# A graph attention layer: the node phase as a pipeline of two-block units inside the edge loop

### Which function is being tuned?

```python
q = x @ Wq + bq;  k = x @ Wk + bk;  v = x @ Wv + bv;  e = edge_attr @ We
k_e = k[src] + e;  v_e = v[src] + e
a = exp(sum_d(q[dst] * k_e) / sqrt(16) - max)        # per edge and head
out = segment_sum(a * v_e, dst) / segment_sum(a, dst)
x_r = x @ Wskip + bskip
beta = sigmoid(concat[out, x_r, out - x_r] @ Wbeta)
out = beta * x_r + (1 - beta) * out
out = x + relu(layernorm(out) * gamma + beta_ln)
return layernorm(x + out)                            # without weights
```

### What was edited?

The node phase is cut into 49 units of two blocks, each carried through 17 stages. `plan()` sets, from the expected spread of destinations, in which step of the edge loop each stage of each unit is done; a unit starts when its rows' sums should be stored. Two more units hold the 392 first rows: they are corrected as before, but then run through the node stages themselves and are scattered into the result instead of the sums. After the 196 steps the remaining stages are drained in 28 further steps. The reciprocal square root moves from GpSimd's power to ScalarE's logarithm and exponential, the scale and shift of the first normalization to ScalarE on transposed rows (TensorE transposes there and back, adding 2·x by a doubled identity), and GpSimd's three node operations go away. The logits keep only four pairs, in a ring. The general path gets a node loop of its own.

```diff
+IN_LOOP = (0, 1, 1, 1, 2, 1, 1, 1, 1, 1, 2, 1, 2, 1, 1, 1, 2)
+BEHIND = (0, 1, 1, 1, 1, 1, 1, 1, 1, 1, 1, 1, 1, 1, 1, 1, 2)
+STEPS = PAIRS + 28
+def plan():
+    at, ready = {}, []
+    p0 = 0
+    for u in range(ALL_UNITS):
+        if u < UNITS:
+            done = PAIRS * math.sqrt(min(1.0, (u + 1) * UW / N_NODES))
+            p0 = max(p0 + 1, math.ceil(done + 5.2))
+            if p0 < PAIRS + 4:
+                p0 += p0 % 2
+            ready.append(min(GROUPS, 2 * p0 - 8))
+        else:
+            p0 += 1
+        step = p0
+        for stage, near, far in zip(STAGES, IN_LOOP, BEHIND):
+            step += near if step + near <= PAIRS else far
+            at.setdefault(stage, {}).setdefault(step, []).append(u)
...
 # SyncE, in each step
+                    for u in due("xr", q):
+                        if u < UNITS:
+                            load_unit(u)
+                    for u in due("out", q):
+                        if u < UNITS:
+                            store_unit(u)
...
 # GpSimd
-                pool.wait_ge(put_ok, 1)
-                pool.wait_ge(fix_ok, FK)
-                for k in range(FK):
-                    pool.indirect_dma_start(
-                        out=sum_tab[:, :], out_offset=bass.IndirectOffsetOnAxis(ap=put_i[:, k:k + 1], axis=0),
-                        in_=base[:, k, :], in_offset=None, bounds_check=ROWS - 1, oob_is_err=False,
-                    ).then_inc(fix_st, 16)
...
+                for p in range(2):
+                    pool.wait_ge(rows_out[p], 16 * ((UNITS + 1 - p) // 2))
+                for k in range(FK):
+                    u = UNITS + k // 2
+                    if k % 2 == 0:
+                        pool.wait_ge(norm_ok, u + 1)
+                    pool.indirect_dma_start(
+                        out=out[:, :], out_offset=bass.IndirectOffsetOnAxis(ap=put_i[:, k:k + 1], axis=0),
+                        in_=u_row[0:FP, u % 4, k % 2, :], in_offset=None, bounds_check=OUT_BLOCKS * P - 1, oob_is_err=False,
+                    ).then_inc(spot_out, 16)
...
 # TensorE, before the sums of a pair's first group (project) and second group (turn, turn_back)
+                for k in range(2):
+                    pe.matmul(xr_to[0:m, k, :], u_xt[:, u % 8, k, 0:m], wskip[:, :], start=True, stop=False)
+                    mm = pe.matmul(xr_to[0:m, k, :], ones_f[:, 0:m], skip_row[:, :], start=False, stop=True)
...
+                    mm = pe.transpose(turn_to[:, k, 0:m], u_mix[0:m, u % 3, k, :], ident[0:m, 0:m])
...
+                    pe.matmul(to[0:m, k, :], u_bent[:, u % 3, k, 0:m], ident[:, :], start=True, stop=False)
+                    mm = pe.matmul(to[0:m, k, :], u_xt[:, u % 8, k, 0:m], ident2, start=False, stop=True)
...
 # ScalarE: see, bend, fetch_rows after the sums of a step; the rest before the weights' exponentials
+            def inverse(u, which):
+                act.activation(u_log[0:m, which, u % 8, :], u_mv[0:m, which, s:s + 2, 1], ACT.Ln, bias=eps_b[0:m, :]
+                               ).then_inc(log_ok[which], 1)
+                act.wait_ge(log_ok[which], u + 1)
+                act.activation(u_inv[0:m, which, u % 8, :], u_log[0:m, which, u % 8, :], ACT.Exp, scale=-0.5
+                               ).then_inc(inv_ok[which], 1)
...
 # VectorE, at the end of each step
+            def unit_part(t):
+                for u in due("gate", t):
+                    gate(u)
+                for u in due("off1", t):
+                    offset(u, 0)
+                for u in due("off2", t):
+                    offset(u, 1)
+                for u in due("mix", t):
+                    mix(u)
+                for u in due("spread", t):
+                    row_spread(u)
+                for u in due("xr", t):
+                    attention(u)
```

More of the change, by code:

```diff
@@ L13 @@
+import math
 from contextlib import ExitStack
@@ L53 @@
 TSLOTS = 3
-FB = 7
 ROUND = 4
@@ L59 @@
 ZERO_W = BLOCKS * AC // ZERO_DMAS
+UNITS = OUT_BLOCKS // 2
+ALL_UNITS = UNITS + 2
+UW = 2 * P
+CG = C + 1
+STAGES = ("xr", "seen", "gate", "keep", "mix", "inv1", "off1", "unit", "turn", "bend", "back", "rows", "spread", "inv2",
+          "off2", "norm", "out")
+IN_LOOP = (0, 1, 1, 1, 2, 1, 1, 1, 1, 1, 2, 1, 2, 1, 1, 1, 2)
[17 more added lines that the diff above has]
+            at.setdefault(stage, {}).setdefault(step, []).append(u)
+    last = max(max(steps) for steps in at.values())
+    assert last < STEPS and max(ready) == GROUPS
+    return at, ready
 def build(nc, xT, x, eaT, srcT, dstT, dst, edgeT, w, out):
@@ L206, in part @@
             return view.rearrange(f"p ({' '.join(names)}) -> p {' '.join(names)}", **dict(zip(names, shape)))
[L209 to L226, removed]
+        ring = part(ROUND, TILES_Q * H)
+        u_sum = part(4, 2, AC)
+        u_xt = part(8, 2, P)
+        u_xr = part(3, 2, CG)
+        u_mix = part(3, 2, C)
+        u_bent = part(3, 2, P)
+        u_row = part(4, 2, C)
+        u_junk = part(2, C)
+        u_rz = part(8, 2, H)
+        u_gate = part(5, 8, 2)
+        u_bn = part(2, 8 * 2, 6)
+        u_mv = part(2, 8 * 2, 2)
+        u_inv = part(2, 8, 2)
+        u_off = part(2, 8, 2)
+        u_log = part(2, 8, 2)
+        eps_b = sb("eps_b", [P, 1])
+        ident2 = part(P)
+        near_b = part(EDGES_G // 2).bitcast(BF16)
+        assert carve[0] <= TILES * H
+        spot_x = kv[0:FP, 1, :, :].rearrange("p t c -> p (t c)")[:, 0:FK * C].rearrange("p (k c) -> p k c", k=FK)
+        h_sum = wv[:, 0, 0, :]
+        h_xt = ea[:, 0, 0:P]
+        h_xr = kv[:, 0, 0, 0:CG]
+        h_mix = kv[:, 1, 0, 0:C]
+        h_bent = kv[:, 2, 0, 0:P]
+        h_row = kv[:, 3, 0, 0:C]
+        h_junk = kv[:, 0, 1, 0:C]
+        h_rz = kv[:, 0, 2, 0:H]
+        h_gate = kv[:, 1, 2, 0:8]
+        h_bn = kv[:, 2, 2, 0:6]
+        h_mv = kv[:, 3, 2, 0:2]
+        h_var = kv[:, 3, 3, 0:4]
         kvq_ld = sem("kvq_ld")
@@ L297, in build @@
         sums_st = sem("sums_st")
-        n_ld = [sem(f"n_ld{p}") for p in range(2)]
-        x_ld = [sem(f"x_ld{p}") for p in range(2)]
-        nxt_ld = [sem(f"nxt_ld{p}") for p in range(2)]
+        rows_ld = [sem(f"rows_ld{p}") for p in range(2)]
+        rows_out = [sem(f"rows_out{p}") for p in range(2)]
+        spot_ld = sem("spot_ld")
+        spot_mm = sem("spot_mm")
+        spot_ev = sem("spot_ev")
+        spot_out = sem("spot_out")
+        xr_mm = sem("xr_mm")
+        turn_mm = sem("turn_mm")
+        back_mm = sem("back_mm")
+        xr_ev = sem("xr_ev")
+        gexp_ok = sem("gexp_ok")
+        keep_ok = sem("keep_ok")
+        unit_ok = sem("unit_ok")
+        bend_ok = sem("bend_ok")
+        row_ev = sem("row_ev")
+        norm_ok = sem("norm_ok")
+        den_ok = sem("den_ok")
+        rz_ok = sem("rz_ok")
+        att_ok = sem("att_ok")
+        score_ok = sem("score_ok")
+        gden_ok = sem("gden_ok")
+        beta_ok = sem("beta_ok")
+        gate_ready = sem("gate_ready")
+        mix_ok = sem("mix_ok")
+        bn_ok = [sem(f"bn_ok{k}") for k in range(2)]
+        mv_ok = [sem(f"mv_ok{k}") for k in range(2)]
+        inv_ok = [sem(f"inv_ok{k}") for k in range(2)]
+        log_ok = [sem(f"log_ok{k}") for k in range(2)]
+        eps_ok = sem("eps_ok")
+        off_ok = [sem(f"off_ok{k}") for k in range(2)]
+        ident2_ok = sem("ident2_ok")
+        h_ld = sem("h_ld")
+        h_st = sem("h_st")
+        h_pe = sem("h_pe")
+        h_act = sem("h_act")
+        h_dve = sem("h_dve")
         g_low_ok = sem("g_low_ok")
@@ L312, in build @@
         store_free = sem("store_free")
+        wskip_ok = sem("wskip_ok")
         stats_in = sem("stats_in")
[L314 to L338, removed]
         block = ctx.enter_context(nc.Block())
@@ L353, in build, with due, height, unit_sums @@
         tab_banks = [e_ps[0], e_ps[1], q_ps[0]]
-        skip_banks = tab_banks
         G_OWN, G_EXP, G_WV, G_DVE = 4, 18, 20, 23
-        batches = OUT_BLOCKS // FB
+        H_DVE, H_ACT, H_PE = 14, 10, 3
+        at, ready = plan()
+        SPOT_STEP = [t for t, us in at["xr"].items() if UNITS in us][0]
+        def due(stage, t):
+            return at[stage].get(t, [])
+        def height(u):
+            return P if u < UNITS else FP
+        def unit_sums(u):
+            return u_sum[:, u % 4, :, :] if u < UNITS else base[:, 2 * (u - UNITS):2 * (u - UNITS) + 2, :]
+        xr_to = sum_ps[0][:, AC:AC + 2 * CG].rearrange("p (k c) -> p k c", k=2)
+        turn_to = sum_ps[1][:, AC:AC + UW].rearrange("p (k c) -> p k c", k=2)
+        spot_to = e_ps[0][:, 0:FK * FP].rearrange("p (k c) -> p k c", k=FK)
+        late_to = e_ps[1][:, 0:UW].rearrange("p (k c) -> p k c", k=2)
+        back_step = {u: t for t, us in at["back"].items() for u in us}
+        def back_to(u):
+            return late_to if back_step[u] >= PAIRS + 2 else turn_to
         @block.sync
@@ L508, in _ @@
                     sp.wait_ge(g_io[k], 16 * TILES)
[L511 to L548, removed]
+                with sp.Fori(0, OUT_BLOCKS) as b:
```

(241 more changed lines are left out.)

462 lines of the change are left out of this document (195 added, 267 removed).

### Where does the old version spend its time?

How to read it: one execution, slowest core, us unless ns; L and a number is a source line. 1 busy time by engine, 2 the same in 40 slices (tenths; PEclk the granted TensorE clock), 3 DMA queues, 4 the chain that set the end, 5 groups by cost and what they waited for, 6 DMA issues and landing times.

```text
span 2326.4 us, 41675 instructions
## 1 busy us (share of the span) xinstructions
PE 1670.0 (72%) x10614; PEld 1457.1 (63%) x10614; DVE 1804.4 (78%) x3713; ACT 991.0 (43%) x3206; POOL 1640.6 (71%) x1686
## 2 busy tenths in 40 slices
PE   6777777777777767777777767767677777767773
PEld 3366776666666667666667666667666776754442
DVE  6587878777787777787777877777777778766997
ACT  0044444444444444444444444444444444432555
POOL 0177777777777777777777777777777777744776
PEclk9989889999899998999898999998999889875555
DMA  8977777777777777777777776777777777752442
GB/s 259 289 226 212 214 207 213 212 206 212 211 208 214 208 209 212 209 211 211 207 213 210 210 212 205 213 210 210 211 211 207 213 209 213 204 137 78 128 135 81
DMA packets 313430, 468.71 MB, mean 201 GB/s; under 512 B 47134, under 2 KB 210402, under 8 KB 313110
## 3 DMA queue, kind: packets, MB, share of 16 engines
q1 hardware_dynamic: 237688, 260.14, 37.3%
q0 software_dynamic: 75520, 206.05, 30.6%
HBM read 415.27 MB, written 50.74 MB: 200 GB/s over the span
## 4 chain that ended last, share of the span: by engine, by line
POOL 50%; issue 20%; DVE 17%; DMA 8%; PE 3%; SPq 0%; ACT 0%; DVEq 0%; POOLq 0%; ACTq 0%
POOL kv L578 50%; DMA kv<-kv_tab,src_all 6%; DVE kve L1080 4%; DVE logit L1311 2%; DVE n_bn L1336 2%; DVE prod L1091 2%; DVE hot_ne L1141 1%; DVE logit L1328 1%; DMA xt_buf<-xT 1%; PE e_ps L702 1%; DVE logit L1099 1%; DVE wv L1129 1%; DVE n_mv L1341 1%; DVE logit L1303 1%; PE q_ps L702 1%
## 5 line engine op out<-in xcount | busy, mean ns | idle before, releaser
L578 POOL DMA_INDIRECT kv<-kv_tab,src_all x1568 | 1483.3, 946 | 524.7 <-issue 502.8
L1080 DVE TENSOR_TENSOR kve<-kv,e_ps 128x1024 f32<-128x1024 f32 x392 | 477.4, 1219 | 404.4 <-DMA kv<-kv_tab,src_all 403.6
L726 PE MATMUL e_ps<-we,ea 128*128 128x128 f32 x3136 | 488.7, 305 | 412.1 <-DVE kve L1080 401.9
L726 PEld LDWEIGHTS e_ps<-we,ea 128*128 128x128 f32 x3136 | 422.1, 209 | 467.4 <-DVE kve L1080 374.7
L867 ACT ACTIVATE dist_en<-iota_n,neg_rel 128x128 bf16<-128x128 f32 x1568 | 498.4, 392 | 0.0
L891 ACT ACTIVATE wt_ps<-logit,used_b 128x64 f32<-128x64 f32 x196 | 62.3, 318 | 969.4 <-issue 969.4
L739 PE MATMUL q_ps<-q_win,hot_ne 128*128 128x128 f32 x3136 | 475.0, 317 | 0.0
L739 PEld LDWEIGHTS q_ps<-q_win,hot_ne 128*128 128x128 f32 x3136 | 462.2, 234 | 0.0
L767 PE MATMUL sum_ps<-wv,hot_en 128*128 128x136 f32 x3136 | 411.9, 285 | 4.0 <-ACT sums L904 2.0
L767 PEld LDWEIGHTS sum_ps<-wv,hot_en 128*128 128x128 f32 x3136 | 378.2, 191 | 36.2 <-issue 33.3
L1141 DVE TENSOR_TENSOR hot_ne<-row_b,wt_ps 128x512 f32<-128x512 bf16 x392 | 250.7, 681 | 13.7 <-DMA row_b<-rel_row 13.7
(11 more groups left out here) (113 smaller groups left out, 1073.8 us busy)
## 6 DMA issues: line engine op xcount, KB each, us to landing
ea<-eaT SPq DMA_DIRECT2D x196, 512.0 KB
row_b<-rel_row SPq DMA_DIRECT2D x196, 256.0 KB
kv<-kv_tab,src_all POOLq DMA_INDIRECT x1568
q_win<-q_tab SPq DMA_DIRECT2D x392, 64.0 KB
sum_tab<-sums SPq DMA_DIRECT2D x392, 59.5 KB
kv_tab<-tab_buf SPq DMA_DIRECT2D x33, 384.0 KB, 2.9
logit<-sum_tab SPq DMA_DIRECT2D x14, 476.0 KB, 5.3
xt_buf<-xT SPq DMA_DIRECT2D x33, 192.0 KB, 3.4
```

Of the source, the lines that this page charges most:

```text
L578: pool.indirect_dma_start(out=kv[:, s, t, :], out_offset=None, in_=kv_tab[:, :], in_offset=bass.IndirectOffsetOnAxis(ap=src_all[:, tile:ti ...
L726: mm = pe.matmul(e_ps[u][:, t * P:(t + 1) * P], ea[:, par, (u * TILES_G + t) * P:(u * TILES_G + t + 1) * P], we[:, :], start=True, stop=True)
L1080: dve.tensor_tensor(kve[:, s, :, :, :], kv[:, s, :, :].rearrange("p t (a c) -> p t a c", a=2), e4.to_broadcast([P, TILES_G, 2, C]), ALU.ad ...
```

### What were the times without the change?

| quantity | before |
|---|---|
| time, median of 3 runs | 2328.09 us (2325.86 to 2328.18) |
| profiled execution: its time / span of its trace | 2328.24 us / 2326.4 us |
| busy share: TensorE, VectorE, ScalarE, GpSimd | 72%, 78%, 43%, 71% |
| DMA, mean over the span | 201 GB/s |
| chain of waits that ended last: GpSimd, issue, VectorE, DMA | 50%, 20%, 17%, 8% |

### Did it help?

The kernel now needs 3.9% less time.

| quantity | before | after |
|---|---|---|
| time, median of 4 runs | 2327.72 us | 2237.86 us (2235.55 to 2239.20) |
| ratio, after to before | | 0.9614 (95% interval 0.9598 to 0.9631) |
| profiled execution: its time / span of its trace | 2328.24 / 2326.4 us | 2235.55 / 2233.7 us |
| busy share: TensorE, VectorE, ScalarE, GpSimd | 72%, 78%, 43%, 71% | 75%, 81%, 61%, 67% |

The change makes the kernel about 90 us faster. The prediction was 2172 us, 66 us less than was measured. The groups by line of the changed kernel answer to the earlier trace rows: busy us and mean ns of one instruction, then the engine's idle time before them and what ended it.

What follows compares the result with a forecast made beforehand. GpSimd's gathers were taken to bound the edge loop, with the node work moved under them: 2328 - 224 (node phase) + 28 (left behind the loop) + 40 (lost in the loop) = 2172 us, range 2135 to 2225.

Steps and rivals of the forecast that it cites:

- GpSimd bounds the loop: Edge loop: 1568 gathers of 946 ns, 321 ns of issue between them, about 10.1 us a pair; gathers stay as they are.
- 40 us lost in the loop: Edge loop: VectorE overruns by 15 us in all, plus 25 us for waits in the in-order queues.
- 5 us of VectorE for a unit: Node work moved into the edge loop: about 4.3 us a unit, taken as 5 us with small dependent instructions.
- 25 us for waits: Edge loop: 25 us added for waits on ScalarE and TensorE in the in-order queues.
- the 4.4 us that two pairs leave free: Edge loop near its end: a unit every 2 pairs, VectorE free 4.4 us, overrun about 0.6 us a unit.
- One unit's chain of some 16 steps and a scatter: about 28 us in place of 224: Behind the loop: after the correction of shared rows, only this remains of the node phase's 224 us.
- strongest way to slower: ScalarE: alternating logarithm and exponential reload its table, 204 loads, 262 us; all on the loop's path, 2434 us; slower 0.05.
- 4.3 us a unit: VectorE's node work, read from the node phase before at 95% of 224 us.

### Why was the prediction right in direction and wrong in size?

**Main cause of the outcome.** The node phase left the tail for the idle time that VectorE and ScalarE have under GpSimd's gathers: from the last gather to the end the kernel took 260.2 us before and takes 160.8 us now, while the last gather starts only 6.7 us later. The gain is these 99 us less 7 us. It stops there because nine units are still in flight when the loop's 196 steps end, with six more to start, and ScalarE must work through them: it is busy 102 of the 132 us between 2090 and 2222 us, 57.7 us of that with 45 table loads. With every table load taken out (a cheap function in place of the logarithm) the kernel took 2183.8 us instead of 2237.9; with the loads taken out only behind the loop, 2191.8 us.

**GpSimd bounds the loop: right.** The gathers kept 947 ns each (946 before) with 514 us of issue between them (503 before). GpSimd waited 15.9 us in all for buffers of rows to come free (21.9 us before).

**40 us lost in the loop: too much.** The prediction took 5 us of VectorE for a unit and added 25 us for waits. Measured, the last gather moved by 6.7 us. Windows from 1700 to 2000 us, before and then after (us; busy time and count of TensorE, its weight loads, VectorE, ScalarE and GpSimd; TensorE's clock, DMA share, GB/s):

```profile
1700.00:2000.00 300.00, 221.49 (x1530) 202.13 (x1530) 234.30 (x420) 135.24 (x450) 226.88 (x241) 0.91 0.72 210
```

```profile
1700.00:2000.00 300.00, 251.33 (x1722) 231.37 (x1723) 273.93 (x672) 241.77 (x662) 227.01 (x240) 0.89 0.77 224
```

VectorE was busy 273.9 us after against 234.3 us before, with 13 units' scores in that stretch. The loop's own instructions came to 6.4 us less in the later window, where parts of one pair fall outside it, so the units took about 46 us, 3.5 us each. That fits into the 4.4 us that two pairs leave free. VectorE's waits in the same stretch (us in total, times, longest), before and then after:

```profile
DVE kve L1080 <- DMA kv<-kv_tab,src_all: 62.3, 33, 3.6
```

```profile
DVE wv L1307 <- ACT wt_ps L976: 17.1, 10, 2.4
DVE kve L1256 <- DMA kv<-kv_tab,src_all: 3.5, 4, 1.2
```

The waits for gathered rows shrank from 62.3 to 3.5 us, so there is little room left; a new wait of 17.1 us for ScalarE's weights stands in their place. The 33 us too many here were luck for the sum: they hid a third of what was too few behind the loop.

**"One unit's chain of some 16 steps and a scatter: about 28 us in place of 224": the step that failed.** With the 36.3 us from the last gather (2066.2 us) to the node phase of before (2102.5 us), which hold the correction of shared rows, the forecast was 64.3 us from the last gather to the end; it is 160.8 us. The 28 us had no row behind them. The sum counted the latency of the last unit and put the work on the units around it at nothing. A unit is 20 steps deep in the loop (17 behind it) and units start every two or four steps near the end, so by the plan nine are in flight when the loop's 196 steps end, and six more, the two of shared rows among them, start behind it. Their stages share one ScalarE. The last unit's corrected rows are first touched 78.6 us behind the last gather, where the forecast had 36.3, and from there to the end it takes 82.2 us instead of 28. A run with the last four units left out and the same number of steps took 2188.8 us, 12.3 us a unit less. Three parts of the 96.5 us too few were measured: 46 to 54 us of table loads; 15.1 us because TensorE's turn back waited for ScalarE to read the other bank, though it writes a bank of its own (2222.8 us without that wait); and with both gone (2170.9 us) still 99.0 us behind the last gather, 34.7 us more than was forecast. Of these 34.7 us the trace puts about 22 ahead of the last unit's start (58.5 us behind the last gather against 36.3) and about 12.5 in its own chain (40.6 us against 28). Without loads and wait the chain of waits over the 99.0 us spends more on TensorE (46 us) than on ScalarE (16 us). So even the latency of a single unit was put too low. What TensorE's lower clock (0.58 granted from 2090 to 2150 us, against 0.89 to 0.91 in the loop) has in this remainder was not tested.

**The table loads: seen, and put in the wrong place.** The prediction named 204 loads of 1283 ns as its strongest way to slower, priced at 262 us if all lay on the loop's path. All 204 came. The 158 inside the loop cost about 8 us together; ScalarE was idle there more than half of the time before (busy 135 of 300 us), which left room for them. The 46 behind it cost 46 us. As a rival to the whole forecast it was wrong; as a term of the tail it was missing.

"ScalarE: Activation LUTs" of the Trainium skill, in its section on table sets, says that a logarithm and an exponential can share one set and need one load. The trace differs: 102 loads stand ahead of the 102 logarithms and 102 ahead of the exponentials behind them, so in this build each change between these two functions came with a load.

### What carries over to other kernels?

When a phase is moved into a loop's idle time as a pipeline, price what is left behind the loop as the work of all units in flight on the engine that has most to do for them, not as the latency of the last one; the depth in steps over the steps between starts gives their number. When that work is cut, the chain between the engines in each step is what remains to be priced. An extra cost on an engine, like a table load, is nearly free where that engine idles (0.05 us a load here) and costs most of its length where it has become the bound (1.0 of 1.28 us), so it is counted by where it falls. And in the drain, look for waits that were right for the loop's buffers and aren't needed any more.

### What did the runs show that was not expected?

**Table loads take 1283 ns and little more.** The timeline of ScalarE at the end of the changed kernel (start us, us, engine, line):

```profile
2215.67 1.28 ACT L1033 ACT_TABLE_LOAD   x1
2216.96 0.30 ACT L1033 ACTIVATE logit<-logit,eps_b 98x2 f32<-98x2 f32 x1
2217.28 1.28 ACT L1036 ACT_TABLE_LOAD   x1
2218.57 0.20 ACT L1036 ACTIVATE logit<-logit 98x2 f32<-98x2 f32 x1
```

From the first load's start to the next one's is 1.61 us, with a logarithm of 0.30 us between. The section on what a load costs, in "ScalarE: Activation LUTs" of the Trainium skill, adds about 1380 ns of drain to about 1283 ns of load. Here 0.03 us are left for a drain, and the measured 1 us a load behind the loop is no more than the load alone.

**The same VectorE instruction has long cases beside GpSimd's arithmetic.** The score over 128x128 elements in the node phase of before, and in the changed kernel:

```profile
L1311 DVE CUSTOM_DVE_ANT_0 logit<-logit,w_out x91: 280/287/2203, 2122.8 to 2295.3; 128x128 f32<-128x128 f32 x91
```

```profile
L1340 DVE CUSTOM_DVE_ANT_0 logit<-logit,w_out x98: 281/292/360, 468.6 to 2133.5; 128x128 f32<-128x128 f32 x98
```

The median is alike, 287 and 292 ns, but before some took up to 2203 ns, and the mean there was 537 ns. In that node phase GpSimd ran elementwise operations of 2.0 to 2.2 us each; in the changed kernel it runs none. One long case and the GpSimd operation beside it (start us, us):

```profile
2139.09 2.05 POOL L652 TENSOR_TENSOR logit<-logit 128x896 f32<-128x896 f32 x1 [0.23 <-DVE logit L1303]
...
2139.26 2.03 DVE L1311 CUSTOM_DVE_ANT_0 logit<-logit,w_out 128x128 f32<-128x128 f32 x1
```

Of the 91 scores in this stretch, 13 took 2.02 to 2.20 us. Every one of them began 0.02 to 0.17 us behind the start of such an operation and ended about 0.15 us behind its end; of the 78 short ones none began while one ran. So the trace shows these scores held until GpSimd's operation was done, though no run took the operations away alone. The 13 cases cost about 23 us more than at the median, 0.5 us for each of 49 units, which is over half of the difference between the 4.3 us a unit that the prediction read from the node phase (95% of 224 us over 49 units) and the 3.5 us that a unit cost VectorE in the loop.
